# A running maximum on GpSimd in place of a reduction on VectorE, and a reordered last stage

## The diff under test

Each unit's last reduction on VectorE goes away. GpSimd keeps `negm`, the negated maximum so far: it negates the first chunk's partial maxima, and for each of the three other chunks does an add, a maximum with zero and a subtraction. The first two of those three are done before the last chunk's reductions are awaited. In the last stage VectorE does all residual adds (with layernorm's statistics) before the first mix, and all mixes before the gated adds. The product k and the product r become separate jobs of TensorE, and square and gate separate jobs of ScalarE, and all three engines' orders are rewritten.

```diff
-        negm = sb("negm", [P, 2, UT, HQ], F32)
+        excess = sb("excess", [P, UT, HQ], F32)
+        negm = sb("negm", [P, UT, HQ], F32)
...
+            def lower(n, j):
+
+                part = mpart[:, n % 2, :, :, j]
+                link(pool.tensor_tensor(excess[:, :, :], part, negm[:, :, :], ALU.add))
+                link(pool.tensor_scalar(excess[:, :, :], excess[:, :, :], 0.0, None, ALU.max))
+                link(pool.tensor_tensor(negm[:, :, :], negm[:, :, :], excess[:, :, :], ALU.subtract))
+
+            def begin_max(n):
+
+                pool.wait_ge(pair_used, 2 * (n * STEPS + UT * (CHUNKS - 1)))
+                link(pool.tensor_scalar(negm[:, :, :], mpart[:, n % 2, :, :, 0], -1.0, None, ALU.mult))
+                for j in range(1, CHUNKS - 1):
+                    lower(n, j)
+
             def put_max(n):
 
                 q = quad_of(n)
-                pool.wait_ge(neg_s, n + 1)
+                begin_max(n)
+                pool.wait_ge(pair_used, 2 * (n + 1) * STEPS)
+                lower(n, CHUNKS - 1)
...
             store_att3(0)
             store_att3(1)
+            store_att3(2)
             last_norm(0)
-            store_att3(2)
             late_ht(3, 0)
+            store_att3(3)
             last_norm(1)
-            store_att3(3)
             late_ht(3, 1)
-            ffn(0)
             last_norm(2)
-            ffn(1)
             late_ht(3, 2)
             last_norm(3)
+            square(0)
             late_ht(3, 3)
-            ffn(2)
-            ffn(3)
+            gate(0)
+            for i in range(1, CHUNKS):
+                square(i)
+                gate(i)
...
+            lin_proj(CHUNKS - 1)
             turn_last(1)
-            ffn_rk(0)
-            lin_proj(CHUNKS - 1)
+            pe.wait_ge(ht_s, NORMS.index((3, 2)))
+            keep_busy(5)
+            turn_last(2)
+            ffn_k(0)
+            ffn_r(0)
+            ffn_k(1)
+            turn_last(3)
+            ffn_r(1)
             ffn_v(0)
-            ffn_rk(1)
-            pe.wait_ge(ht_s, NORMS.index((3, 2)))
-            keep_busy(6)
-            turn_last(2)
+            ffn_k(2)
             ffn_v(1)
-            pe.wait_ge(ht_s, NORMS.index((3, 3)))
-            keep_busy(4)
-            turn_last(3)
-            ffn_rk(2)
-            ffn_rk(3)
+            ffn_r(2)
+            ffn_k(3)
+            ffn_r(3)
             ffn_v(2)
             ffn_v(3)
...
+                if s == 0 and n >= 2:
+                    dve.wait_ge(max_s, n - 1)
...
-                if s == STEPS - 1:
-                    put_max(n)
-
-            def put_max(n):
-
-
-                dve.wait_ge(pair_used, 2 * (n + 1) * STEPS)
-                if n >= 2:
-                    dve.wait_ge(max_s, n - 1)
-                dve.tensor_reduce(negm[:, n % 2], mpart[:, n % 2], AX.X, ALU.max, negate=True).then_inc(neg_s, 1)
...
             lin_scale(0)
             lin_scale(1)
+            lin_add(0)
+            lin_scale(2)
+            lin_add(1)
+            lin_scale(3)
+            lin_add(2)
+            lin_add(3)
             for i in range(CHUNKS):
-                if i >= 2:
-                    mix(CHUNKS + i - 2, i - 2)
-                lin_add(i)
-                if i + 2 < CHUNKS:
-                    lin_scale(i + 2)
+                mix(CHUNKS + i, i)
             for i in range(CHUNKS):
                 gate_add(CHUNKS + i, i, 2 + 3 * (i % 2))
-                if i + 2 < CHUNKS:
-                    mix(CHUNKS + i + 2, i + 2)
```

More of the change, by code:

```diff
@@ L276, in build @@
         pair_used = sem("pair_used")
-        neg_s = sem("max_reduced")
         max_s = sem("max_ready")
@@ L485, in add_value_bias @@
                 ins.then_inc(values_s, 1)
+            def lower(n, j):
[8 more added lines that the diff above has]
+                    lower(n, j)
             def put_max(n):
                 q = quad_of(n)
-                pool.wait_ge(neg_s, n + 1)
+                begin_max(n)
+                pool.wait_ge(pair_used, 2 * (n + 1) * STEPS)
+                lower(n, CHUNKS - 1)
                 tiles = slice(first_tile(n), first_tile(n) + UT)
                 slot = qn[:, tiles, HQ * q:HQ * q + HQ, S_MAX]
-                link(pool.tensor_copy(slot, negm[:, n % 2]))
-                pool.tensor_tensor(qn[:, tiles, HQ * q:HQ * q + HQ, S_MAX + 1], negm[:, n % 2], slot,
+                link(pool.tensor_copy(slot, negm[:, :, :]))
+                pool.tensor_tensor(qn[:, tiles, HQ * q:HQ * q + HQ, S_MAX + 1], negm[:, :, :], slot,
                                    ALU.subtract).then_inc(max_s, 1)
@@ L750, in _, with square @@
             store_q3(CHUNKS - 1)
-            def ffn(i):
+            def square(i):
                 q = CHUNKS + i
@@ L761, in ffn, with gate @@
                 act.activation(ks[:, i % 2, :], kr, ACT.Square).then_inc(ks_s, 1)
+            def gate(i):
+                q = CHUNKS + i
                 act.wait_ge(r_s, q + 1)
@@ L991, in natural, with product_k, product_r @@
                 return last
-            def products_rk(q, i, r_bank, k_bank):
+            def product_k(q, i, k_bank):
                 pe.wait_ge(mix_s, 2 * q + 1)
                 pe.matmul(ps[:, k_bank, :], wcol("k"), xk[:, i % 2, :], start=True, stop=True).then_inc(kk_s, 1)
+            def product_r(q, i, r_bank):
                 pe.wait_ge(mix_s, 2 * q + 2)
@@ L1009, in late_job @@
                         pe.wait_ge(x1_s, CHUNKS)
-                        products_rk(i, i, B_LAST_R, B_LAST_KV)
-                    else:
-                        products_rk(i, i, B_R, B_KV)
+                        product_k(i, i, B_LAST_KV)
+                        product_r(i, i, B_LAST_R)
+                    else:
+                        product_k(i, i, B_KV)
+                        product_r(i, i, B_R)
                 elif job == "v":
@@ L1120, in _, with ffn_k, ffn_r @@
                 late_job(job, i)
-            def ffn_rk(i):
+            def ffn_k(i):
                 q = CHUNKS + i
-                b = 3 * (i % 2)
+                if i >= 2:
+                    pe.wait_ge(ks_s, q - 1)
+                product_k(q, i, 3 * (i % 2) + 1)
+            def ffn_r(i):
+                q = CHUNKS + i
                 if i >= 2:
                     pe.wait_ge(sg_s, q - 1)
-                    pe.wait_ge(ks_s, q - 1)
-                products_rk(q, i, b, b + 1)
+                product_r(q, i, 3 * (i % 2))
             def ffn_v(i):
```

## What the kernel has to compute

```python
x = x + attention(layernorm(x))        # softmax over 2048 keys, 16 heads of 8 values
x = x + ffn(layernorm(x))
x = x + linear_attention(layernorm(x)) # relu(q), relu(k), context of 8x8 for each head
x = x + ffn(layernorm(x))

def ffn(x):                            # x_prev: x moved down by one row
    xr = mu_r * x + (1 - mu_r) * x_prev
    xk = mu_k * x + (1 - mu_k) * x_prev
    return sigmoid(xr @ W_r.T) * (square(relu(xk @ W_k.T)) @ W_v.T)
```

## Where the time went without the edit

| | before |
|---|---|
| median of three runs | 730.12 us |
| profiled execution, its time | 730.14 us |
| profiled execution, span | 728.3 us |
| PE busy | 688.0 us (94%) |
| DVE busy | 672.5 us (92%) |
| ACT busy | 626.4 us (86%) |
| POOL busy | 187.6 us (26%) |
| L1307, maximum reductions of DVE | 512, 1219 ns mean |
| L690, exponentials of ACT | 1024, 595 ns mean |
| L492, negated maximum to the queries on POOL | 32, 219 ns mean |
| TensorE's granted clock, 200 to 660 us | 1.00 |

### One profiled run, no edit

How to read it: one execution, slowest core, us unless ns; L and a number is a source line. 1 busy time by engine, 2 the same in 40 slices (tenths; PEclk the granted TensorE clock), 3 DMA queues, 4 the chain that set the end, 5 groups by cost and what they waited for, 6 DMA issues and landing times. The chain is left out here.

```text
span 728.3 us, 18787 instructions
## 1 busy us (share of the span) xinstructions
PE 688.0 (94%) x7867; PEld 267.3 (37%) x7867; DVE 672.5 (92%) x808; ACT 626.4 (86%) x1160; POOL 187.6 (26%) x310
## 2 busy tenths in 40 slices
PE   7779899999999999999999999999999999998876
PEld 4443233333333333333333333333333333345664
DVE  7799899999999999999999999999999999885485
ACT  6549799999999999999999999999999999965245
POOL 7948535555003000300030003000300030121331
PEclk9999999999999999999999999999999999999999
DMA  4001212000000000000000000000000000000002
GB/s 127 9 16 34 44 37 46 20 16 17 16 16 17 16 15 17 16 16 15 17 16 16 16 17 16 17 15 16 17 16 16 17 16 9 8 3 0 2 0 59
DMA packets 50244, 14.92 MB, mean 20 GB/s; under 512 B 45680, under 2 KB 49904, under 8 KB 50160
## 3 DMA queue, kind: packets, MB, share of 16 engines
q1 hardware_dynamic: 50160, 13.72, 8.6%
HBM read 2.29 MB, written 1.05 MB: 5 GB/s over the span
## 5 line engine op out<-in xcount | busy, mean ns | idle before, releaser
L1307 DVE TENSOR_REDUCE mpart<-ps 128x2 f32<-128x1024 f32 x512 | 584.3, 1219 | 14.7 <-PE ps L891 14.4
L690 ACT ACTIVATE probs<-ps 128x512 f32<-128x512 f32 x1024 | 554.2, 595 | 33.8 <-PE ps L956 15.3
L906 PE MATMUL ps<-probs,vt 128*32 128x256 f32 x4096 | 328.1, 392 | 2.2 <-ACT kn_raw L679 2.1
L956 PE MATMUL ps<-qb,kb 64*128 64x256 bf16 x2048 | 204.4, 275 | 5.9 <-DMA qb<-qn_raw 3.8
L891 PE MATMUL ps<-kb,qa 64*128 64x512 bf16 x1024 | 197.5, 383 | 5.9 <-ACT kb L606 3.4
L956 PEld LDWEIGHTS ps<-qb,kb 64*128 64x128 bf16 x2048 | 59.9, 94 | 219.0 <-ACT probs L690 192.3
L906 PEld LDWEIGHTS ps<-probs,vt 128*32 128x32 f32 x4096 | 80.9, 108 | 136.8 <-issue 74.2
L492 POOL CAST qn_raw<-negm 128x8 bf16<-128x8 f32 x32 | 7.0, 219 | 447.6 <-DVE negm L1319 447.6
L891 PEld LDWEIGHTS ps<-kb,qa 64*128 64x128 bf16 x1024 | 50.1, 93 | 48.8 <-DVE mpart L1307 8.6
L523 POOL TENSOR_TENSOR rsum<-first_raw,negone 128x32 f32<-128x32 f32 x7 | 38.0, 5434 | 0.0
L989 PE MATMUL ps<-w,qn_raw 128*128 128x128 f32 x128 | 17.1, 279 | 2.7 <-DVE qn_raw L1398 2.2
(11 more groups left out here) (123 smaller groups left out, 355.9 us busy)
## 6 DMA issues: line engine op xcount, KB each, us to landing
x<-x_dram SPq DMA_DIRECT2D x4, 256.0 KB, 6.3
qb<-qn_raw SPq DMA_TRANSPOSE x64, 2.4
out_dram<-x SPq DMA_DIRECT2D x4, 256.0 KB, 2.3
qa<-qn_raw SPq DMA_TRANSPOSE x62, 2.4
w<-w_dram SPq DMA_DIRECT2D x1, 641.0 KB, 7.7
kb<-kn_raw SPq DMA_TRANSPOSE x32, 2.4
w<-w_dram SPq DMA_DIRECT2D x1, 384.0 KB, 5.7
kc<-k_dram SPq DMA_DIRECT2D x1, 192.0 KB, 2.9
```

Source lines behind the costliest of these rows:

```text
L690: act.activation(probs[:, j % PROBS, :], ps[:, bank(key), :], ACT.Exp, scale=SCALE).then_inc(ring_used, 1)
L906: last = pe.matmul(ps[32 * h:32 * h + 32, B_OUT, cols], vt[:, 2 * s + half, HQ * quad_of(n) + h, :], probs[:, j % PROBS, half * QW:(half + ...
L956: last = pe.matmul(ps[:, bank(key), half * QW:(half + 1) * QW], kb[rows, 2 * quad_of(n) + h // 2, tile * P:(tile + 1) * P], qb[rows, n % 2 ...
L1307: dve.tensor_reduce(mpart[:, n % 2, t, 2 * pr:2 * pr + 2, j], ps[:, B_PAIR + 2 * pr:B_PAIR + 2 * pr + 2, :], AX.X, ALU.max).then_inc(pair_ ...
```

## On the chip

New time over old: 0.9897, so faster.

The changed kernel takes 721.88 us (median of 4 runs, 721.62 to 724.54), the kernel before 729.86 us (median of 4, 729.22 to 731.21). The ratio is 0.9897, with a 95% interval of 0.9873 to 0.992: 8 us or 1.1% faster. The profiled execution has a span of 719.8 us instead of 728.3 us.

A forecast was written before the change was run, and what follows sets the result against it. VectorE and TensorE were taken to run level mid-kernel, with TensorE the limit in the last stage. 730.1 - 5.4 (loop) - 2.5 (last stage) = 722.2, taken as 722.6 us for new waits, between 719.5 and 726.5 us.

The forecast's parts named there:

- the last stage: End of the kernel: with adds first TensorE is the limit, and the gated adds end near 723, not 725.5: 2.5 us.
- The pause of VectorE: Attention loop, between two units' maximum reductions: VectorE's pause costs 0.24 us in a unit.
- the earlier adds: Last stage: with adds before mixes, the last add starts near 705 instead of 709.41; last mix ends near 715.5, not 720.2.
- The loop's term: Attention loop: 22 to 24 of 31 units each gain the pause of 0.24 us, 5.4 us.
- Which units gain: Attention loop: units with turned sums on TensorE leave VectorE spare time and gain nothing; 22 to 24 of 31 gain.
- The queries with the maximum: Between units: GpSimd's three more operations, 0.9 us, delay query transposes, but these are needed some 9 us later: hidden.
- new waits: Whole kernel: some of the gain will be lost to new waits, so 722.6 us was taken instead of 722.2.
- The strongest way to a slower kernel: Attention loop: GpSimd's ten operations hold up VectorE's reductions by 0.06 us each; 11 us lost, 739 us; slower: 0.05.

## Review

### Why the prediction was right, and which of its terms were off

The forecast was 722.6 us, between 719.5 and 726.5, with 5.4 us from the attention loop and 2.5 us from the last stage. Measured were 721.88 us, with 5.54 us ahead of the last stage and 2.90 us in it. The pause of VectorE and the earlier adds were the right places to look. The loop's term came out right partly by luck, since it counted too few units and overlooked waits of TensorE.

**The main cause is the pause that VectorE no longer makes at the end of each unit of the attention loop.** With the running maximum on GpSimd alone, and the last stage as it was, the kernel took 724.59 us instead of 730.25. Four units took 73.62 us before and take 72.74 us now, so the pause was worth 0.22 us a unit, and 27 of the 32 units gain it. The forecast had 0.24 us.

**What the pause consisted of.** The forecast took it as a whole. With the wait for VectorE's own last result put back, and no reduction added, four units took 0.48 us more: 0.12 us of a unit's 0.22 are the wait, and only 0.10 us are left for the reduction that profiles as 0.19 us. Maximum reductions otherwise start 1.13 us apart with durations of 1.21 us, so their ends overlap by 0.08 us. That a wait for the last one's end takes this overlap away would explain 0.08 us of the 0.12; where the rest comes from isn't shown. The Trainium skill, VectorE: DVE Perf Modes, section "The DRAIN you can't avoid", reports eight copies that took the same time with a semaphore after each as with one at the end. Reductions from PSUM in this kernel differ from that: here a wait for the own last result costs 0.12 us, and the measurement decides.

**Which units gain: this step was wrong.** The forecast excluded the units in which TensorE transposes finished attention sums, one in four, because VectorE would have spare time there, and counted 22 to 24 of 31. The stretch of four units with such a unit in it gained all of 4 x 0.22 us. Only in the units that also do the attention output's transposes and projection, one in eight, is the pause hidden, since VectorE waits 0.91 us for TensorE there in both kernels, as its timelines before and then now show:

```profile
362.45 3.49 DVE L1307 TENSOR_REDUCE mpart<-ps 128x2 f32<-128x1024 f32 x3 [0.24 <-PE ps L891]
...
381.88 3.49 DVE L1307 TENSOR_REDUCE mpart<-ps 128x2 f32<-128x1024 f32 x3 [0.91 <-PE ps L891]
```

```profile
359.39 13.67 DVE L1340 TENSOR_REDUCE mpart<-ps 128x2 f32<-128x1024 f32 x12 [0.24 <-PE ps L912]
...
378.82 54.39 DVE L1340 TENSOR_REDUCE mpart<-ps 128x2 f32<-128x1024 f32 x48 [0.91 <-PE ps L912]
```

Eight units took 148.35 us before (510.80 less 362.45) and take 146.81 us now (506.20 less 359.39), 1.54 us less, which is seven pauses. The loop has three such units, and the first two units gain nothing either (below). So 27 of 32 units gain, 5.9 us at 0.22 us each.

**The queries with the maximum: this step was wrong too.** GpSimd's result goes into the queries, which DMAs transpose for TensorE's next scores. The forecast held that GpSimd's three more operations behind the last partial maximum are hidden, since the transposed queries are needed some 9 us after the old place of VectorE's last reduction. The operations did delay the transposes, by about 0.7 us: they were issued 0.85 us behind the end of the last reduction before (422.85 less 422.00), and 1.5 us now. In a unit of the changed kernel the last reduction ended at 308.2 us, the first transpose was issued at 309.72 us, the second landed at 315.4 us, and the scores would have begun at 314.8 us: 6.6 us behind the reduction, not 9. A transpose mostly lands 2.4 us after its issue, which fits, but it took up to 4.6 us. Then TensorE waits:

```profile
309.72 2.46 SPq L338 DMA_TRANSPOSE qb<-qn_raw  x2
...
315.42 0.12 PEld L977 LDWEIGHTS ps<-qb,kb 64*128 64x128 bf16 x4 [1.08 <-DMA qb<-qn_raw]
315.42 0.39 PE L977 MATMUL ps<-qb,kb 64*128 64x256 bf16 x4 [0.60 <-DMA qb<-qn_raw]
```

These lines are from the changed kernel's timeline of 307 to 317 us. From 200 to 600 us there were 4 such weight-load waits of 2.6 us in all, of which matmuls felt 0.8 us; there were none before. From 80 to 660 us the changed kernel has 8 such waits, the kernel before has 2, and the one without GpSimd's additions, maxima and subtractions has 2. What they cost in time is small and not settled. The 24 units from 140 us on took 445.04 us before (585.53 less 140.49); less 21 pauses of 0.22 us that would be 440.42 us, and the changed kernel took 440.78 us (580.28 less 139.50). But with the running maximum alone they took 440.29 us, with 9 such waits over 80 to 660 us. So more units gained than forecast, waits that the forecast held hidden took up to 0.4 us back, and the two errors, of opposite sign, left the loop's term right: 5.54 us, where 5.4 was forecast and 0.4 us of the whole sum was kept back for new waits.

**The start of the loop gains nothing.** The second unit's queries are turned only when eight key transposes ahead of them in SP's queue are issued. That was at 70.99 us before and is at 71.04 us now, so the scores began at 75.59 us and 75.53 us. VectorE is through with what it can do 0.7 us earlier (73.28 us instead of 74.00) and waits all the longer, as its timelines before and then now show:

```profile
76.24 2.56 DVE L1307 TENSOR_REDUCE mpart<-ps 128x2 f32<-128x1024 f32 x2 [2.24 <-PE ps L891]
```

```profile
76.53 1.23 DVE L1340 TENSOR_REDUCE mpart<-ps 128x2 f32<-128x1024 f32 x1 [3.25 <-PE ps L912]
```

The forecast didn't see this.

**GpSimd doesn't disturb VectorE.** The strongest way to a slower kernel was that each added operation holds up a reduction by 0.06 us, and costs 11 us in all. Without the nine additions, maxima and subtractions of a unit, 64 reductions took 72.46 us instead of 72.50: 0.01 us a unit, where that forecast would have 0.54 us for nine operations. The tenth, the first chunk's negation, stayed in; but reductions start 1.13 us apart in the kernel before too, which has none of the ten. The Trainium skill, GPSIMD Engine Reference, section 1, Specifications, says that the two engines contend when VectorE's instruction is in a 2-port performance mode or has two SBUF inputs. The reductions here have one input, in PSUM, and the trace agrees.

**The last stage went as forecast, and a little further.** Told from the mark at which VectorE masks the context of linear attention (688.80 us before, 683.26 us now), the last add was forecast at 16.2 us (705 less 688.80) and came at 15.5, the last mix at 26.7 and ended at 26.7, the last product at 32.2 and ended at 31.7, the end at about 34.2 and came at 33.8. With the new last stage alone, the stretch was as short (33.86 us), and with the products k and r joined again it was 33.47 us: separate jobs for k and r bring nothing there. From the last layernorm's transposes on TensorE works almost without a break (12.33 of the 13 us from 702 to 715 us), so it sets the end, as forecast. The gain fits the adds ahead of the mixes: the last chunk's add, which starts its layernorm, no longer stands behind two mixes of VectorE, it begins 15.5 us behind the mark instead of 20.6, and the transposes of that layernorm on TensorE begin 22.9 us behind it instead of 27.2. These are their lines before and now:

```profile
716.04 0.66 PE L809 MATMUL ps<-kc,xn 128*128 128x128 f32 x4 [0.48 <-ACT xn L572]
```

```profile
706.14 0.66 PE L830 MATMUL ps<-kc,xn 128*128 128x128 f32 x4 [0.61 <-ACT xn L588]
```

No run moved the adds alone: the orders of TensorE and ScalarE changed with them, and TensorE runs five filler matmuls there instead of ten, so what each of these brings isn't shown.

### What to carry to other kernels

Where two engines run level, a small reduction is worth its start-to-start distance in the bottleneck's stream, with the wait for its own input included, and not its duration in the profile: here 0.22 us instead of 0.19, of which about half was the wait. Moving such a step to an idle engine can pay even if it needs ten operations there, as it did here, but count the longer chain against the earliest need of its result and against the slowest transfer, not the median one. In a tail of several chunks, put the step that starts the next chunk's longest chain ahead of work that only feeds a later queue.

### What the runs showed of the hardware

In six of the seven profiles TensorE's granted clock falls after the wait for the second unit's queries to the lower of its two levels, 1.2 GHz instead of 2.4. It had been at full speed, and TensorE then stood idle for 2.75 to 3.99 us. How long it stays low differs from execution to execution. The next lines give stretches of 5 us of the changed kernel and then of the one with k and r joined. Their columns are start and end, length, busy time of PE, PEld, DVE, ACT and POOL, the mean granted clock, and the DMA share and rate:

```profile
75.00:80.00 5.00, 4.47 (x38) 1.31 (x42) 2.54 (x3) 2.48 (x5) 4.49 (x10) 0.66 0.25 53
80.00:85.00 5.00, 5.00 (x68) 1.65 (x62) 5.00 (x5) 4.90 (x10) 4.29 (x12) 1.00 0.18 36
```

```profile
75.00:80.00 5.00, 4.23 (x32) 1.18 (x34) 2.40 (x2) 2.17 (x4) 4.51 (x10) 0.52 0.23 47
80.00:85.00 5.00, 5.00 (x56) 1.44 (x52) 3.80 (x5) 3.79 (x8) 3.30 (x8) 0.80 0.20 41
```

While it is low, reductions come 1.97 us apart instead of 1.13 (VectorE's timeline of the kernel with k and r joined, 72 to 82 us):

```profile
76.85 1.23 DVE L1340 TENSOR_REDUCE mpart<-ps 128x2 f32<-128x1024 f32 x1 [3.82 <-PE ps L912]
78.82 1.23 DVE L1340 TENSOR_REDUCE mpart<-ps 128x2 f32<-128x1024 f32 x1 [0.75 <-PE ps L912]
80.80 1.23 DVE L1340 TENSOR_REDUCE mpart<-ps 128x2 f32<-128x1024 f32 x1 [0.76 <-PE ps L912]
```

In the seventh profile, that of the kernel without GpSimd's additions, TensorE's matmuls waited there for 1.38 us only, and the clock stayed at 1.00 from 75 to 80 us. It had been low earlier, 0.60 and 0.71 in the 10 us from 55 us on; the changed kernel had 0.66 and then 1.00 there, the one with k and r joined 1.00 and 1.00.

At 140 us the changed kernel and the one with k and r joined, whose programs are the same up to there, are 1.81 us apart, and 1.49 us of that arise behind the wait: from VectorE's first reduction behind it to that point it is 64.46 us with k and r joined and 62.97 us in the changed kernel. Such a difference hides effects of a few tenths in the whole time, and it is a cost of the wait for the transposes that the change leaves in place.
